# Eight-core transformer block: a wait of SyncE ahead of the encoder load, and a wait of GpSimd ahead of the bias rows

## The diff under test

SyncE waits until the query weights (`d_wq`) have landed before it issues the load of the encoder states, and with it everything behind it in its program: the mask, the value weights, the units. The key weights are issued ahead of the wait. GpSimd waits for `ln_xn` to reach 2 + r before `add_bias(r)` with r of 1 to 5: that is the `xn` of the layer norm of the same rows. `add_bias(0)` keeps its waits.

```diff
@@ -268,6 +268,8 @@
             for i, loaded in enumerate((d_wq, d_wk, d_wv)):
                 blocks(w_qkv[:, :, i * D:(i + 1) * D], w_qkv_in[:, i * D:(i + 1) * D]).then_inc(loaded, 16)
                 if loaded is d_wk:
+
+                    sp.wait_ge(d_wq, 16)
                     blocks(enc_tok[:, :, :], enc_in).then_inc(d_enc, 16)
                     sp.dma_start(mask[0][:, :], mask_self).then_inc(d_mask, 16)
             for u in range(3):
@@ -352,6 +354,8 @@
                 else:
                     pool.wait_ge(d_rows, 16)
                     pool.wait_ge(x_new, r)
+
+                    pool.wait_ge(ln_xn, KT + r)
                 pool.tensor_tensor(x_bias[:, :], x_acc[:, 0, :], rows[:, r, :], ALU.add).then_inc(xb_new, 1)
```

## The program it belongs to

```python
# block 0: 16 heads of 16; block 1: twice cross-attention with 16 heads of 128
ln = layernorm(x);  q, k, v = split(ln @ w_qkv + b_qkv)
x = x + attention(q, k, v, mask) @ w_ao + b_ao
ln = layernorm(x);  k, v = split(enc @ w_kv + b_kv)
x = x + attention(ln @ w_q + b_q, k, v, mask2) @ w_co + b_co
x = x + gelu(layernorm(x) @ w1 + b1) @ w2 + b2
for i in (1, 2):
    h = layernorm(x)
    kh, vh = enc @ wk[i] + bk[i], enc @ wv[i] + bv[i]   # and one learned key and value more
    x = x + softmax(h @ wq[i] . kh / sqrt(128)) @ vh @ wo[i] + bo[i]
x = x + gelu(layernorm(x) @ w_fc1 + b_fc1) @ w_fc2 + b_fc2
```

## Where the time went without the edit

| | |
|---|---|
| median of 3 runs | 187.09 us (186.41 to 188.5) |
| the profiled execution | 188.05 us |
| its span, slowest core (all: 184.0 to 186.3) | 186.3 us |
| PE busy | 176.3 us (95%) |
| DVE, ACT, POOL busy | 88.0, 97.0, 22.6 us |
| granted TensorE clock, all cores | 1.00 |
| `raw_kv`, 512 KB a load, issue to landing | 12.0 us (median) |
| `raw_vb`, 256 KB a load, issue to landing | 12.2 us (median) |

### Its profile

One profiled execution on the slowest core, in us unless ns is written; L12 is line 12 of the kernel. 1 busy time (PEld: TensorE's weight loads), 2 busy tenths in 40 slices (PEclk: granted clock), 3 DMA queues, 4 the chain that ended last, 5 costly groups with the idle time before them and its releaser, 6 DMA issues.

```text
span 186.3 us, 3591 instructions; the slowest of 8 cores (184.0 to 186.3 us)
## 1 busy us (share of the span) xinstructions
PE 176.3 (95%) x1194; PEld 152.3 (82%) x1194; DVE 88.0 (47%) x288; ACT 97.0 (52%) x258; POOL 22.6 (12%) x46
## 2 busy tenths in 40 slices
PE   7898879999999999998999999999999999999794
PEld 7776558888787887976989999988898899988692
DVE  1546971243996136024673354450646664650400
ACT  3145796243699552623365564475335565676250
POOL 3301310015122003032101010000400000000300
PEclk9999999999999999999999999999999999999999
DMA  4899999989991007889997478258600088000000
GB/s 107 225 202 320 292 261 308 244 291 293 155 325 65 0 4 127 140 262 294 190 331 293 76 132 278 82 147 193 174 0 5 0 224 212 20 0 0 4 0 28
DMA packets 16194, 29.36 MB, mean 158 GB/s; under 512 B 1456, under 2 KB 7344, under 8 KB 16176
## 3 DMA queue, kind: packets, MB, share of 16 engines
q1 hardware_dynamic: 15888, 28.97, 57.7%
q10 hardware_dynamic: 288, 0.16, 0.4%
HBM read 29.00 MB, written 0.13 MB: 156 GB/s over the span
## 4 chain that ended last, share of the span: by engine, by line
PE 63%; DVE 4%; issue 2%; ACT 2%; POOL 1%; DVEq 0%; ACTq 0%; POOLq 0%
PE bank L826 10%; PE bank L823 9%; PE quad L1022 8%; PE quad L1035 7%; PE bank L1069 7%; PE bank L1057 6%; PE quad L999 4%; PE bank L1007 4%; PE quad L1044 4%; DVE tm L662 1%; PE bank L908 1%; PE quad L1057 1%; PE bank L893 1%; DVE x_acc L616 1%; POOL rstd L346 1%
## 5 line engine op out<-in xcount | busy, mean ns | idle before, releaser
L826 PE MATMUL bank<-raw_kv,encT 128*128 128x256 f32 x128 | 33.5, 384 | 0.8 <-DVE vals L610 0.8
L823 PE MATMUL bank<-encT,raw_kv 128*128 128x256 f32 x128 | 33.4, 383 | 0.9 <-DMA raw_kv<-in_kv 0.9
L426 ACT ACTIVATE keys<-bank,vec 128x256 f32<-128x256 f32 x32 | 15.2, 474 | 24.4 <-PE bank L823 24.4
L826 PEld LDWEIGHTS bank<-raw_kv,encT 128*128 128x128 f32 x128 | 22.8, 190 | 5.0 <-DVE vals L610 1.6
L823 PEld LDWEIGHTS bank<-encT,raw_kv 128*128 128x128 f32 x128 | 22.7, 190 | 4.9 <-issue 2.3
L725 DVE TENSOR_REDUCE nm<-quad 128x1 f32<-128x257 f32 x32 | 13.6, 425 | 26.3 <-PE quad L1035 26.2
L534 ACT ACTIVATE pt<-quad 128x256 f32<-128x256 f32 x32 | 12.3, 385 | 20.0 <-PE quad L1044 20.0
L610 DVE TENSOR_TENSOR vals<-bank,v_bias 128x256 f32<-128x256 f32 x32 | 13.3, 415 | 17.5 <-PE bank L826 14.8
L1022 PE MATMUL quad<-hT,raw_q 128*128 128x128 f32 x128 | 19.6, 276 | 0.0
L1069 PE MATMUL bank<-raw_o,c 128*128 128x256 f32 x64 | 19.3, 384 | 0.0
L540 ACT ACTIVATE pr<-quad,nm 128x257 f32<-128x257 f32 x32 | 15.1, 473 | 7.8 <-DVE nm L725 7.8
(11 more groups left out here) (92 smaller groups left out, 240.6 us busy)
## 6 DMA issues: line engine op xcount, KB each, us to landing
raw_kv<-in_kv SPq DMA_DIRECT2D x16, 512.0 KB, 12.0
raw_vb<-in_vb SPq DMA_DIRECT2D x16, 256.0 KB, 12.2
raw_q<-in_q SPq DMA_DIRECT2D x16, 256.0 KB, 6.1
raw_o<-in_o SPq DMA_DIRECT2D x16, 256.0 KB, 6.3
w_up<-in_w SPq DMA_DIRECT2D x1, 1024.0 KB, 16.5
w_down<-in_w SPq DMA_DIRECT2D x1, 1024.0 KB, 21.0
w_up<-in_wf SPq DMA_DIRECT2D x4, 256.0 KB, 3.8
w_down<-in_wf SPq DMA_DIRECT2D x4, 256.0 KB, 4.5
```

Of the source, the lines that this page charges most:

```text
L426: act.activation(unit_keys(u)[:, r, 0:S], fill_bank(p)[:, 0:S], ACT.Identity, bias=col("bk", 2 * u + r), scale=1.0).then_inc(f_key, 1)
L823: last = pe.matmul(dst, w[:, at], encT[:, k, :], start=(k == 0), stop=(k == KD - 1))
L826: last = pe.matmul(dst, encT[:, k, r * P:(r + 1) * P], w[:, at], start=(k == 0), stop=(k == KD - 1))
```

## Timing with the edit

The kernel now needs 1.8% more time.

| | before | after |
|---|---|---|
| median of 4 runs | 186.92 us | 190.72 us (189.61 to 191.19) |
| ratio to before | | 1.0176, 95% interval 1.0121 to 1.0232 |
| the profiled execution | 188.05 us | 190.62 us |
| its slowest core | 186.3 us | 188.8 us |
| DVE busy on that core | 88.0 us | 84.5 us |

The kernel is slower by 1.8%.

The account below looks back on a forecast made before the run. TensorE, busy for 95% of the span, was taken as the bound, so only its idle places counted. 187.1 - 0.8 (normalisations) + 0 (hold) = 186.3 us, range 184.9 to 187.9 us.

Parts of the forecast that it names:

- The bias additions behind the normalised rows: Later layer norms: five normalisations return to 0.41 us, 0.39 us each; TensorE shows two, so 0.8 us gained.
- The gain of the hold: Head of the kernel: query weights land earlier, perhaps at 6 us; hT limits what TensorE gets back to 0.2 us.
- The cost of the hold: Later loads issue about 3.5 us later, but nearly full DMA engines shrink the slip; hold put at 0, give or take 1 us.
- the strongest way to the other side: Issuing pause empties DMA engines for 2 us; first unit and value weights land later, TensorE's wait at 15.74 us grows: 188.3 us.

## Review

### Why the prediction was wrong

The hold of SyncE is the cause of the slowdown, and its two ways into the time are shown by removal. With SyncE's wait taken out and GpSimd's kept, the kernel took 186.36 us against 187.15 us before (ratio 0.9947). With both waits it took 190.72 us against 186.92 us (ratio 1.0176). So the hold costs about 2.3% (1.0176 over 0.9947, from two chips), some 4.3 us, and GpSimd's wait returns 0.8 us of it. With SyncE's wait alone, on a chip where only cores 4 to 7 ran undisturbed, the slowest of these took 188.75 us against 184.9 us before, 3.9 us more. The two ways: the value weights of the first block land late, and GpSimd, held up by late bias rows, is late with the value biases; each time TensorE stands idle, and on several cores it then has half its clock.

**The bias additions behind the normalised rows: right, in mechanism and size.** The forecast was 0.39 us in each of two layer norms where TensorE stands idle, 0.8 us in all, and nothing elsewhere. It counted five slow normalisations where there were four, which changes nothing in the sum. All now take 0.41 us, TensorE's waits fell by 0.39 us in the fifth and 0.39 us in the seventh layer norm, and alone this part measured 0.8 us (0.4 to 1.5 us by its interval). The Trainium skill, "SBUF — State Buffer", section "SBUF: two separate sides", says that VectorE in a two-port mode and GpSimd take a shared port pair by an exclusive lock, for the whole instruction. The trace agrees in direction: 0.80 us with GpSimd's addition alongside, 0.41 us without. It names no mode, and it does not show a full block: in the fifth layer norm the addition ended at 84.11 us and the normalisation, 0.41 us long by itself, at 84.26 us, only 0.15 us behind it.

**The gain of the hold: right, and small.** The forecast was at most 0.2 us from query weights that land earlier. They landed over 1 us earlier, by 6.75 us on core 7, TensorE's wait ahead of the queries fell from 0.73 to 0.63 us there, and what is left of it is for the layer norm's `hT`.

**The cost of the hold: this step failed.** It said that the DMA engines are nearly full from 5 us on, so that later loads would slip by less than the pause of 3.5 us (it was 3.8 to 4.2 us), and it put the whole at 0, give or take 1 us. Three things were wrong with it.

- The engines were full before because SyncE issued ahead. With nothing issued between the key weights and 6.75 us they stood at 23% from 6 to 8 us, where they had been at 91%. All these loads are issued by SyncE, and while it waited no backlog was left.
- The step looked at the first load for which TensorE already waited, the first unit, and not at the value weights, which had no visible wait on the slowest core because they had slack. Issued at 7.67 us instead of 3.61 us (core 7) they came too late on four of eight cores, by 1.6 to 3.6 us. With the value weights put ahead of the hold this wait vanished on all cores.
- The step followed the slip only to 16 us, and took it for one number. The issue of the bias rows slipped by 0.6 to 4.0 us, depending on the core, 1.6 us in the mean, and the slowest core sets the time. On core 1 it was worst: the bias rows were issued 4.0 us later than in the profile before, GpSimd's bias addition began 4.0 us later, at 45.94 us, and behind it, by GpSimd's order alone, stood three additions that VectorE and then TensorE needed. TensorE waited 2.82 us. With those three put ahead of the bias addition, no core waited longer than 0.4 us there.

**The size of the strongest way to the other side: too small.** It was half of the right one, a pause that empties the DMA engines and value weights that land later, priced at 188.3 us with a loss of 2.0 us; the bias rows were not in it. It also missed that here TensorE did not go on at full speed after its longest waits. After 2.82 us idle core 1 was granted 0.90 of the clock from 46 to 48 us, 0.50 from 48 to 50 and 0.75 from 50 to 52, which takes 0.2 + 1.0 + 0.5 = 1.7 us of full speed. With the wait that is 4.5 us, and core 1 slipped by 4.8 - 0.3 = 4.5 us there. On core 7 the half clock lasted from about 15 to 21.5 us around a wait of 3.55 us and took 3.4 us more, but the core was only 3.2 us late at its third layer norm. It had begun 0.9 us earlier, and of the remaining 2.8 us some 1.8 us went into gaps that TensorE had before: 0.87 us of waiting for the first unit, now gone, and 1.9 us idle from 22 to 26 us with VectorE nearly full, now 0.9 us. A shorter wait did not always bring the half clock at once: core 2 waited 1.65 us for its value weights at full clock and lost 1.7 us to it only from 24 to 30 us, and core 0 waited 1.5 us for its value biases and kept 1.00. The Trainium skill, "TensorE: Matmul & The Clock Gate", section "Part 1: The HAM clock gate", has it that the idle engine falls to 1.2 GHz and that activity brings 2.4 GHz back. The trace agrees with its 0.50 behind the waits of cores 1 and 7; that core 2 fell between 24 and 26 us, busy for 0.94 of the 2 us before and 1.28 of these 2 us, goes beyond an idle engine. No run kept TensorE busy during the wait, so how the loss divides into wait and clock is worked out from the rows and not tested apart.

What stays open. Why the value weights took 7.8 us to land on core 7, into a queue that had just run dry, and came in time on cores 0, 1 and 3, was not tried. With the value weights ahead of the hold and the three additions ahead of the bias addition the kernel still took 187.83 us, 1.5 us more than without the hold. In seven of its ten executions a core stood at 0.991 of the clock or lower, in the profiled one from 24 to 28 us, and only these were slower, 187.7 to 189.1 us against 186.3 to 186.9 us. What brings that half clock about was not tried.

### What to carry to other kernels

Before an issuing engine is made to wait, list all loads behind the wait in its program, with their time of issue and the time at which their consumer runs: a load without a wait in the profile isn't free to move, it only has slack. Look at all cores, since the slip differs between them (0.6 to 4.0 us here) and the slowest sets the time. An in-order engine passes a late load on to work that needs no such data; and a wait of 2 to 3 us of TensorE should be priced with half clock behind it as well: on core 1 a wait of 2.8 us cost 4.5 us.

### What the runs showed of the hardware

- The half clock doesn't need one long wait. Core 0 of the kernel with both repairs (the value weights ahead of the hold, the three additions ahead of the bias addition) fell to 0.52 to 0.63 from 24 to 28 us, after a stretch in which TensorE was busy for 0.66 of 2 us, in pieces, and waited at most 1.3 us at a time. A stretch just as thin (0.66 of 2 us, 22 to 24 us) in the kernel without the hold, core 0, kept 1.00.
- A share near 1 of the DMA engines says little of bandwidth: on core 7 of the changed kernel the engines were 97 to 98% busy from 12 to 16 us and moved 155 and 178 GB/s, and from 20 to 22 us, as busy, 399 GB/s.
- Cores that run the same program differ in which load is late: of the eight of the changed kernel four waited 1.6 us or more for the value weights and three others 1.0 us or more for `vals` by way of the bias rows, so that a single core's profile would have shown half of the cause.
